# Macaron block on eight cores: layer 1's weight conversions to VectorE, normalisation to GpSimd, longer fillers, new orders of work

## The chip, the cores and the metric

The kernel runs on the 8 cores of one Trainium2 chip. The cores don't talk to each other: each computes its own eighth of the output. The metric is the device time in microseconds (us) of the slowest core, and lower is better.

## The reference, cut to what matters

The input is x, 4 batch entries of 1024 tokens with 128 features. The block is a feed-forward network (FFN), an attention and the same FFN again, each on the layer-normalised x and added to it:

```
x = x + 0.5 * ffn(layernorm(x))
x = x + attention(layernorm(x))
x = x + 0.5 * ffn(layernorm(x))

ffn(x):        h = concat([x, -x])
               h = 2 * relu(s0 * (h @ (k0 ? 1 : -1)))      # 256 -> 512
               h = 2 * relu(s1 * (h @ (k1 ? 1 : -1)))      # 512 -> 512
               h = s2 * (h @ (k2 ? 1 : -1))                # 512 -> 128
attention(x):  q, k, v = x Wq' + bq, x Wk' + bk, x Wv' + bv
               qk = q k'
               theta = 0.5 + 0.2 sigmoid(qk) + 0.15 tanh(qk) + 0.1 relu(qk)
               out = softmax(theta) v Wo' + bo
```

The FFN's weights k0, k1, k2 arrive as bytes (0 or 1) and stand for +1 and -1.

## The kernel before, in words

Core 2b + h owns the queries of half h of batch entry b: 512 tokens, in 4 tiles of 128. Keys and values need all 1024 tokens of the entry, so the first FFN is computed for both halves on each core. Its work is cut into **groups** of 256 tokens (two tiles): groups 0 and 1 are the core's own half, 2 and 3 the other half. Groups 4 and 5 are the own half again, in the second FFN.

Every fp32 operand of a large product is split in a high part, rounded by ScalarE, and a low part, the remainder, by VectorE; TensorE multiplies both parts and adds them in PSUM. For one group the FFN goes like this:

- TensorE transposes x (L993), ScalarE and VectorE split it into `xn_t` (`x_high`, `x_low`, L423 and L668).
- `layer_0(g, p)` (L1023): 4 matmuls of 256 columns for half p of the 512 hidden features. `h1_high` (ScalarE, L428) and `h1_low` (VectorE, L674) apply the relu and split.
- `layer_1(g, steps)` (L1032): a step (i, t) is 2 matmuls, for output block i and input block t; 16 steps are a group. They are written out one by one and woven between other work. The weights are `w1[:, t]`, converted from bytes by `middle_weights(t)`: t = 0 and 1 by VectorE (L643), t = 2 and 3 by GpSimd (L369, in the program's text of `pool`). `h2_high` and `h2_low` are again L428 and L674.
- `layer_2(g, steps)` (L1042), `ffn_out` (ScalarE, L437), `transpose_ffn` (L1062), `residual(g)` (VectorE, L685). The factor of a token (`token_factor`, GpSimd, L350 to L356) folds the layer norm of the FFN's input in, from `statistics` and `aggregate` (VectorE, L698 and L703).

Attention needs the normalised x itself. For each group GpSimd forms the deviation's reciprocal (`reciprocal_std`, L362 and L365), VectorE normalises two tiles (`normalise`, L708), and TensorE transposes them (`transpose_keys`, L1067). ScalarE and VectorE split the keys (`key_high`, `key_full`, `key_low`, L713). Then come `queries`, `values`, `scores(h, j)` (L1076: query tile j against the 512 keys of half h), the terms of theta (VectorE: `relu_max` L723, `shift_add` L728, `add_full` L733; ScalarE: `tanh_half` L456, `tanh_full` L460), `transpose_theta` (L1090), `exps` (L464) and `attend` (L1095). `save_half_0`, `denominator`, `join_halves` and `attention_out` put the two halves together.

At the start, `keep_warm(n, bank)` (L1101) issues n matmuls of zeros, 128 columns each: 17 ahead of the first transposes, 5 after `centred_weights`, 2 between the two groups of layer 0.

Nothing is scheduled at run time. Each engine has one queue, in the order in which the code is written, and waits on counting semaphores. `nth(ORDER, key)` turns a place in a list such as `AGGREGATES` into the count to wait for, so the lists at the top of the file must tell the order of the calls. A wait holds up everything behind it on that engine. A second table gives each result its PSUM bank (8 of them), and with it which reader must have finished before a bank is written again.

The DMA queues at the start: SyncE fetches x (groups 0, then 1), the scales, k1's blocks 2 and 3 (L304), x of groups 2 and 3, the attention's weights, k2 and the rest; ScalarE fetches k0 and k1's blocks 0 and 1.

Of the kernel before, what the change touches and what calls it, by code (L numbers as in the profile page):

```python
# [1347 lines left out]
```

## Time and profile before

| | |
|---|---|
| median of 3 runs | 74.58 us (74.13 to 74.79) |
| the profiled execution, device time | 74.49 us |
| its span on the slowest core (core 3) | 72.0 us |
| spans of the eight cores | 71.1 to 72.0 us |
| TensorE matmul busy | 65.3 us (91%), 503 instructions |
| VectorE busy | 53.4 us (74%) |
| ScalarE busy | 37.9 us (53%) |
| GpSimd busy | 18.2 us (25%) |

The span runs from the first to the last instruction of a core; the device time holds some 2.5 us more around it. PE is TensorE, DVE VectorE, ACT ScalarE, POOL GpSimd, SP SyncE. A matmul's own duration in the trace is longer than the distance to the next one, since they are pipelined; the rate is read from how long a row of them takes.

### The profile page before, as it was taken

To read this page: it belongs to the slowest core of one execution; us is meant where nothing else is said; L and a number is where in the kernel's file an instruction comes from. 1 tells how busy PE (TensorE), PEld (TensorE's weight loads), DVE (VectorE), ACT (ScalarE), POOL (GpSimd) and SP (SyncE) were. 2 spreads that over 40 slices of the span, in tenths; PEclk is the share of its full clock that TensorE was granted. 3 is DMA by queue.
4 is the path that set the end of the run, shared out by engine and by line. 5 is a ranking of instruction groups with operands and counts; after the bars stand their busy time and mean duration, and the time that the engine had idled before them with its cause. 6 is when DMAs were issued, how large, how long until landed. Compare 5 with 4: busy or idle time off the path is not lost.

```text
span 72.0 us, 1362 instructions; the slowest of 8 cores (71.1 to 72.0 us)
## 1 busy us (share of the span) xinstructions
PE 65.3 (91%) x503; PEld 60.6 (84%) x503; DVE 53.4 (74%) x162; ACT 37.9 (53%) x85; POOL 18.2 (25%) x45
## 2 busy tenths in 40 slices
PE   4899984999999999999997899599999999999950
PEld 4679974999999999998965569389999999999950
DVE  1034779972789466999999999999999875683460
ACT  0642626353572106586738999929983902923500
POOL 5300998807505154000440000000000000560000
PEclk9999999999999999999999999999999999999999
DMA  0949200000000000000000000000000000000003
GB/s 7 256 98 288 80 0 0 9 0 0 0 0 0 5 0 9 0 0 0 0 0 5 0 0 0 0 0 0 9 0 0 0 0 0 0 9 0 0 10 135
DMA packets 2248, 1.66 MB, mean 23 GB/s; under 512 B 322, under 2 KB 2114, under 8 KB 2242
## 3 DMA queue, kind: packets, MB, share of 16 engines
q1 hardware_dynamic: 1826, 1.31, 6.5%
q10 hardware_dynamic: 416, 0.26, 1.3%
q8 instruction: 4, 0.07, 0.4%
q14 instruction: 2, 0.02, 0.1%
HBM read 1.31 MB, written 0.26 MB: 22 GB/s over the span
## 4 chain that ended last, share of the span: by engine, by line
PE 61%; DVE 16%; DMA 7%; POOL 6%; ACT 3%; SPq 2%; issue 1%
PE bank L1032 31%; PE bank L1095 9%; DMA k_u<-k_dram 7%; POOL w L369 6%; DVE terms L723 5%; PE bank L1042 5%; PE bank L1023 5%; PE bank L1090 4%; DVE x_sb L685 3%; PE bank L1076 2%; PE bank L1062 2%; DVE terms L733 2%; DVE key_t L713 2%; DVE xn L708 1%; ACT tanh_f L460 1%; DVE terms L728 1%
## 5 line engine op out<-in xcount | busy, mean ns | idle before, releaser
L1032 PE MATMUL bank<-h,w 128*128 128x256 f32 x192 | 25.6, 280 | 1.2 <-POOL w L369 1.2
L1032 PEld LDWEIGHTS bank<-h,w 128*128 128x128 f32 x192 | 23.5, 188 | 1.6 <-POOL w L369 1.4
L674 DVE SCALAR_TENSOR_TENSOR h<-bank,h 128x512 fp32r<-128x512 f32 x24 | 15.9, 685 | 6.3 <-ACT h L428 6.2
L428 ACT ACTIVATE h<-bank 128x512 fp32r<-128x512 f32 x24 | 13.9, 600 | 11.1 <-PE bank L1032 5.9
L1095 PE MATMUL bank<-value,p_t 128*128 128x130 f32 x64 | 8.7, 281 | 0.9 <-ACT p_t L464 0.9
L1095 PEld LDWEIGHTS bank<-value,p_t 128*128 128x128 f32 x64 | 7.8, 190 | 1.6 <-ACT p_t L464 1.5
L350 POOL TENSOR_TENSOR token_scale<-mean_var,eps_mhalf 128x2 f32<-128x2 f32 x6 | 1.2, 195 | 29.7 <-DVE mean_var L703 29.7
L1023 PE MATMUL bank<-xn_t,w 128*128 128x256 f32 x48 | 8.5, 318 | 0.0
L1076 PE MATMUL bank<-key_t,query_t 128*128 128x512 f32 x24 | 7.2, 417 | 0.3 <-DVE key_t L713 0.3
L1023 PEld LDWEIGHTS bank<-xn_t,w 128*128 128x128 f32 x48 | 7.4, 225 | 0.0
L1042 PE MATMUL bank<-h,w 128*128 128x256 f32 x40 | 6.4, 283 | 0.0
L728 DVE SCALAR_TENSOR_TENSOR terms<-terms,row_max,tanh_h 128x512 f32<-128x512 f32 x8 | 5.8, 752 | 0.1
L464 ACT ACTIVATE p_t<-bank 128x512 f32<-128x512 f32 x8 | 4.8, 602 | 1.7 <-PE bank L1090 1.6
L369 POOL TENSOR_SCALAR w<-k_u,half_sign 128x512 fp32r<-128x512 uint8 x2 | 4.5, 2246 | 4.5 <-DMA k_u<-k_dram 4.5
L456 ACT ACTIVATE tanh_h<-bank 128x512 f32<-128x512 f32 x8 | 4.8, 609 | 1.4 <-DVE terms L723 1.2
L733 DVE SCALAR_TENSOR_TENSOR terms<-tanh_f,terms 128x512 f32<-128x512 f32 x8 | 5.5, 694 | 0.0
L423 ACT ACTIVATE xn_t<-bank 128x256 fp32r<-128x256 f32 x6 | 2.3, 386 | 5.7 <-PE bank L993 5.7
L1042 PEld LDWEIGHTS bank<-h,w 128*128 128x128 f32 x40 | 5.3, 188 | 0.0
L1076 PEld LDWEIGHTS bank<-key_t,query_t 128*128 128x128 f32 x24 | 4.0, 189 | 1.1 <-DVE key_t L713 0.7
L460 ACT ACTIVATE tanh_f<-bank 128x512 f32<-128x512 f32 x8 | 4.9, 625 | 0.0
L698 DVE BATCH_NORM_STATS2 stats<-x_sb 128x6 f32<-128x128 f32 x20 | 4.8, 280 | 0.1
L685 DVE SCALAR_TENSOR_TENSOR x_sb<-bank,token_scale,x_sb 128x128 f32<-128x128 f32 x10 | 3.0, 347 | 2.2 <-PE bank L1062 2.0
(84 smaller groups left out, 89.1 us busy)
## 6 DMA issues: line engine op xcount, KB each, us to landing
k_u<-k_dram ACTq DMA_DIRECT2D x2, 128.0 KB, 3.0
x_sb<-x_dram SPq DMA_DIRECT2D x2, 128.0 KB, 2.8
x_sb<-x_dram SPq DMA_DIRECT2D x1, 256.0 KB, 5.3
w_raw<-w_dram SPq DMA_DIRECT2D x1, 256.0 KB, 5.5
out_dram<-x_sb SPq DMA_DIRECT2D x2, 128.0 KB, 1.8
k_u<-k_dram SPq DMA_DIRECT2D x1, 128.0 KB, 5.1
k_u<-k_dram SPq DMA_DIRECT2D x1, 64.0 KB, 4.8
bo_wide<-bo_dram SPq DMA_DIRECT2D x1, 64.0 KB, 4.5
```

The costliest lines, as they stand in the source:

```text
L369: nc.gpsimd.tensor_scalar(w1[:, t, :, :], k1_u8[:, t, :].rearrange("p (m i) -> p i m", i=T2), 0.5, half_sign[:, 1:2], ALU.subtract, ALU.mu ...
L428: nc.scalar.activation(out_ap, z, ACT.Relu).then_inc(done, 1)
L460: nc.scalar.activation(tanh_f[:, place(h, j) % 4, :], score_ps(h, j), ACT.Tanh).then_inc(tanh_full_done, 1)
L674: nc.vector.scalar_tensor_tensor(out_ap, z, 0.0, high.bitcast(F32), ALU.max, ALU.subtract).then_inc(done, 1)
L685: last = nc.vector.scalar_tensor_tensor(x_sb[:, j, :], bank[FFN_T_BANK[g]][:, i * D:(i + 1) * D], token_scale[:, 2, g // 4, j:j + 1], x_sb ...
L728: nc.vector.scalar_tensor_tensor(terms[:, h, j, :], terms[:, h, j, :], row_max[:, h, j:j + 1], tanh_h[:, place(h, j) % 4, :], ALU.subtract ...
L733: nc.vector.scalar_tensor_tensor(terms[:, h, j, :], tanh_f[:, place(h, j) % 4, :], K_TANH / (K_SIGMOID / 2), terms[:, h, j, :], ALU.mult, ...
L1023: last = nc.tensor.matmul(bank[Z1_BANK[g][p]][:, i * PAIR:(i + 1) * PAIR], w0[:, 2 * p + i, :], xn_t[:, slot(g), part, :], start=(part == ...
L1032: last = nc.tensor.matmul(z, w1[:, t, i, :], h1[:, slot(g), part, t, :], start=(part == HI and bool(at & START)), stop=(part == LO and boo ...
L1042: last = nc.tensor.matmul(bank[Y_BANK[g]][:, 0:PAIR], w2[:, t, :], h2[:, slot(g), part, t, :], start=(part == HI and bool(at & START)), st ...
L1076: last = nc.tensor.matmul(out_ap, lhs(a), rhs(c), start=(n == 0), stop=(n == 2))
L1095: last = nc.tensor.matmul(att_ps(h, j), p_t[:, place(h, j) % 4, t * P:(t + 1) * P], value[:, h * NJ + t, :], start=(t == 0), stop=(t == NJ ...
```

## The change

Five edits, and no change in what is computed.

1. `middle_weights(2)` and `(3)` move from GpSimd to VectorE, next to `(0)`, ahead of the first `h1_low`; layer 1's first steps take blocks 2 and 3.
2. `normalise` moves from VectorE to GpSimd. GpSimd forms a shift, minus mean times the reciprocal, in two small operations, and then x times reciprocal plus shift for each tile.
3. The fillers are 24 ahead of the first transposes instead of 17, 3 instead of 5 after `centred_weights`, and none between the groups of layer 0.
4. On GpSimd the identity is made ahead of the other constants. TensorE waits for `x_low(0)` ahead of `transpose_pair(1)`, because both now use bank 3.
5. All orders and all PSUM banks are new. Groups 0, 1, 2, 3 replace 0, 1, 3, 2 in most lists.

```
-            def middle_weights(t):
-                nc.gpsimd.tensor_scalar(w1[:, t, :, :], k1_u8[:, t, :].rearrange("p (m i) -> p i m", i=T2), 0.5,
-                                        half_sign[:, 1:2], ALU.subtract, ALU.mult).then_inc(middle_pool, 1)
+            def normalise(g):
+                n = unit(g)
+                k = NORMALISED_POOL.index(g)
+                nc.gpsimd.tensor_tensor(shift[:, 0, n], mean_var[:, 1, n, 0], rstd[:, 1, n],
+                                        ALU.mult).then_inc(shift_step, 1)
+                pool.wait_ge(shift_step, 2 * k + 1)
+                nc.gpsimd.tensor_scalar(shift[:, 1, n], shift[:, 0, n], -1.0, None, ALU.mult).then_inc(shift_step, 1)
+                pool.wait_ge(shift_step, 2 * k + 2)
+                for j in TILES[g]:
+                    last = nc.gpsimd.tensor_scalar(xn[:, j, :], x_sb[:, j, :], rstd[:, 1, j:j + 1],
+                                                   shift[:, 1, j:j + 1], ALU.mult, ALU.add)
+                last.then_inc(normalised_pool, 1)
...
-            constants()
             identity()
+            constants()
-            pool.wait_ge(k1_in[1], 16)
-            pool.wait_ge(half_signs_done, 1)
-            middle_weights(3)
-            middle_weights(2)
...
+            reciprocal_std(1)
+            pool.wait_ge(reciprocal_stds, nth(RECIPROCAL_STDS, 1))
+            normalise(1)
+            token_factor(2)
+            pool.wait_ge(aggregates_done, nth(AGGREGATES, 2, 1))
+            reciprocal_std(2)
+            pool.wait_ge(reciprocal_stds, nth(RECIPROCAL_STDS, 2))
+            normalise(2)
...
-            def normalise(g):
-                for j in TILES[g]:
-                    last = nc.vector.tensor_scalar(xn[:, j, :], x_sb[:, j, :], mean_var[:, 1, j, 0:1],
-                                                   rstd[:, 1, j:j + 1], ALU.subtract, ALU.mult)
-                last.then_inc(normalised_dve, 1)
...
-            keep_warm(17, 7)
+            keep_warm(24, 7)
...
-            keep_warm(5, 7)
+            keep_warm(3, 6)
             pe.wait_ge(x_in[1], 16)
-            pe.wait_ge(s_kept, 1)
+            pe.wait_ge(x_low_done, nth(X_LOW, 0))
             transpose_pair(1)
...
-            pe.wait_ge(normalised_dve, nth(NORMALISED_DVE, 2))
-            transpose_keys(2)
...
+            pe.wait_ge(tanh_full_done, nth(TANH_FULL, 0, 1))
+            pe.wait_ge(normalised_pool, nth(NORMALISED_POOL, 2))
+            transpose_keys(2)
+            scores(0, 3)
+            pe.wait_ge(normalised_pool, nth(NORMALISED_POOL, 3))
+            transpose_keys(3)
+            pe.wait_ge(theta_done, nth(THETA, 0, 0))
+            transpose_theta(0, 0)
...
-SCORES = [(0, 0), (0, 1), (0, 2), (0, 3), (1, 0), (1, 1), (1, 2), (1, 3)]
+SCORES = [(0, 1), (0, 0), (0, 2), (0, 3), (1, 0), (1, 1), (1, 2), (1, 3)]
```

VectorE's queue at the start, before. `k1_u8` to `w1` is a conversion of layer 1's weights, `bank` to `xn_t` is `x_low`, `h1` is `h1_low`.

```order
L639 TENSOR_SCALAR w0<-bank_1,half_sign 128x256
L668 TENSOR_TENSOR xn_t<-bank_6,xn_t 128x256
L643 TENSOR_SCALAR w1<-k1_u8,half_sign 128x512
L674 SCALAR_TENSOR_TENSOR h1<-bank_2,h1 128x512
L674 SCALAR_TENSOR_TENSOR h1<-bank_0,h1 128x512
L643 TENSOR_SCALAR w1<-k1_u8,half_sign 128x512
L698 BN_STATS stats<-x_sb 128x6 x2
```

The same stretch of VectorE's queue now (lines are 13 higher in this part of the changed file):

```order
L652 TENSOR_SCALAR w0<-bank_7,half_sign 128x256
L711 BN_STATS stats<-x_sb 128x6 x2
L656 TENSOR_SCALAR w1<-k1_u8,half_sign 128x512
L681 TENSOR_TENSOR xn_t<-bank_3,xn_t 128x256
L656 TENSOR_SCALAR w1<-k1_u8,half_sign 128x512 x2
L687 SCALAR_TENSOR_TENSOR h1<-bank_1,h1 128x512
L687 SCALAR_TENSOR_TENSOR h1<-bank_6,h1 128x512
L656 TENSOR_SCALAR w1<-k1_u8,half_sign 128x512
```

Three conversions and a pair of statistics now stand ahead of the first `h1_low`, where one conversion stood.

GpSimd's queue, before, from the last reciprocals of the first FFN on:

```order
L362 TENSOR_TENSOR rstd<-mean_var,eps_mhalf 128x2
L365 TENSOR_TENSOR rstd<-rstd,eps_mhalf 128x2
L362 TENSOR_TENSOR rstd<-mean_var,eps_mhalf 128x2
L365 TENSOR_TENSOR rstd<-rstd,eps_mhalf 128x2
L350 TENSOR_TENSOR token_scale<-mean_var,eps_mhalf 128x2
```

GpSimd's queue now, for groups 2 and 3:

```order
L362 TENSOR_TENSOR rstd<-mean_var,eps_mhalf 128x2 [waits aggregates_done]
L365 TENSOR_TENSOR rstd<-rstd,eps_mhalf 128x2 [waits rstd_step]
L371 TENSOR_TENSOR shift<-mean_var,rstd 128x2 [waits reciprocal_stds]
L374 TENSOR_SCALAR shift<-shift 128x2 [waits shift_step]
L377 TENSOR_SCALAR xn<-x_sb,rstd,shift 128x128 [waits shift_step]
L377 TENSOR_SCALAR xn<-x_sb,rstd,shift 128x128
L362 TENSOR_TENSOR rstd<-mean_var,eps_mhalf 128x2 [waits aggregates_done]
L365 TENSOR_TENSOR rstd<-rstd,eps_mhalf 128x2 [waits rstd_step]
L371 TENSOR_TENSOR shift<-mean_var,rstd 128x2 [waits reciprocal_stds]
L374 TENSOR_SCALAR shift<-shift 128x2 [waits shift_step]
L377 TENSOR_SCALAR xn<-x_sb,rstd,shift 128x128 [waits shift_step]
L377 TENSOR_SCALAR xn<-x_sb,rstd,shift 128x128
```

Group 3's reciprocal now stands behind group 2's two tiles.

VectorE's queue at the start of attention, before. `xn` is `normalise`, `terms<-bank` `relu_max`, `terms<-terms` `shift_add`, `terms<-tanh_f` `add_full`, `key_t` `key_low`.

```order
L708 TENSOR_SCALAR xn<-x_sb,mean_var,rstd 128x128 x2
L703 BN_AGGR mean_var<-stats 128x2 x2
L719 TENSOR_TENSOR query_t<-bank_3,query_t 128x256
L723 TENSOR_SCALAR terms,row_max<-bank_1 128x512
L723 TENSOR_SCALAR terms,row_max<-bank_6 128x512
L708 TENSOR_SCALAR xn<-x_sb,mean_var,rstd 128x128 x2
L728 SCALAR_TENSOR_TENSOR terms<-terms,row_max,tanh_h 128x512
L723 TENSOR_SCALAR terms,row_max<-bank_2 128x512
L728 SCALAR_TENSOR_TENSOR terms<-terms,row_max,tanh_h 128x512
L713 SCALAR_TENSOR_TENSOR key_t<-bank_7,key_t 128x256
```

And now:

```order
L730 TENSOR_SCALAR terms,row_max<-bank_7 128x512
L716 BN_AGGR mean_var<-stats 128x2 x2
L730 TENSOR_SCALAR terms,row_max<-bank_2 128x512
L735 SCALAR_TENSOR_TENSOR terms<-terms,row_max,tanh_h 128x512
L730 TENSOR_SCALAR terms,row_max<-bank_0 128x512
L735 SCALAR_TENSOR_TENSOR terms<-terms,row_max,tanh_h 128x512
L740 SCALAR_TENSOR_TENSOR terms<-tanh_f,terms 128x512 x2
L735 SCALAR_TENSOR_TENSOR terms<-terms,row_max,tanh_h 128x512
L720 SCALAR_TENSOR_TENSOR key_t<-bank_6,key_t 128x256
```

Both `xn` pairs are gone from here, and 8 operations of 512 elements stand ahead of the first `key_low` of half 1, where 5 stood.

## Rows read from the trace of the kernel before

**Rows 1.** Spans and granted clock, two of the cores.

```profile
core 3: 72.0 us, clock 1.000
...
core 6: 71.1 us, clock 0.995
```

**Rows 2.** Chain that ended last, core 3, opening: start us, us, what.

```profile
2.01 5.06 DMA k_u<-k_dram
...
7.18 4.50 POOL w L369 x2
...
11.72 1.42 PE bank L1032 x10
```

**Rows 3.** Core 3, TensorE in order of time: start us, us, line, what.

```profile
0.98 1.99 PE L1101 MATMUL bank<-zeros 128*128 128x128 bf16 x17 [0.98 <-DVE zeros L626]
3.21 0.69 PE L993 MATMUL bank<-ident,x_sb 128*128 128x128 f32 x2 [0.24 <-DMA x_sb<-x_dram]
...
11.72 1.42 PE L1032 MATMUL bank<-h,w 128*128 128x256 f32 x10 [1.21 <-POOL w L369]
```

**Rows 4.** The same view: layer 0's second group on core 0, then on core 5.

```profile
8.11 1.99 PE L1023 MATMUL bank<-xn_t,w 128*128 128x256 f32 x8
...
7.72 1.17 PE L1023 MATMUL bank<-xn_t,w 128*128 128x256 f32 x8
```

**Rows 5.** Chain that ended last, core 0 (first row) and core 3 (the others).

```profile
6.41 1.71 PE bank L1023 x8
...
14.72 3.85 PE bank L1032 x34
18.58 0.45 PE bank L1023 x4
```

**Rows 6.** Core 3, VectorE in order of time, opening.

```profile
5.42 0.48 DVE L639 TENSOR_SCALAR w<-bank,half_sign 128x256 fp32r<-128x256 f32 x1 [0.41 <-PE bank L1004]
...
9.32 0.48 DVE L643 TENSOR_SCALAR w<-k_u,half_sign 128x512 fp32r<-128x512 uint8 x1
9.71 0.48 DVE L698 BATCH_NORM_STATS2 stats<-x_sb 128x6 f32<-128x128 f32 x2
```

**Rows 7.** Chain that ended last, core 3, start of attention.

```profile
35.63 0.51 DVE xn L708 x2
...
37.82 0.52 DVE xn L708 x2
...
40.18 0.76 DVE key_t L713 x2
```

**Rows 8.** Busy time of each engine by stretch, core 3.

```profile
40.00:46.20 6.20, 5.09 (x29) 3.56 (x27) 6.20 (x16) 5.97 (x14) 0.00 (x0) 1.00 0.00 0
```

**Rows 9.** Groups by form: busy us, mean ns of one, idle before.

```profile
L369 POOL TENSOR_SCALAR w<-k_u,half_sign 128x512 fp32r<-128x512 uint8 x2 | 4.5, 2246 | 4.5 <-DMA k_u<-k_dram 4.5
L728 DVE SCALAR_TENSOR_TENSOR terms<-terms,row_max,tanh_h 128x512 f32<-128x512 f32 x8 | 5.8, 752 | 0.1
L373 POOL TENSOR_SCALAR w<-k_u 128x512 fp32r<-128x512 uint8 x1 | 0.6, 620 | 0.1
L335 POOL TENSOR_SCALAR_AFFINE_SELECT ident<-ident 128x128 f32<-128x128 f32 x1 | 0.3, 293 | 0.1
L356 POOL TENSOR_SCALAR token_scale<-token_scale,ffn_scale 128x2 f32<-128x2 f32 x6 | 1.8, 297 | 0.6
```

**Rows 10.** Core 3, GpSimd in order of time.

```profile
36.37 0.20 POOL L362 TENSOR_TENSOR rstd<-mean_var,eps_mhalf 128x2 f32<-128x2 f32 x1 [1.10 <-DVE mean_var L703]
36.65 0.69 POOL L365 TENSOR_TENSOR rstd<-rstd,eps_mhalf 128x2 f32<-128x2 f32 x1
```

**Rows 11.** Core 3, TensorE: first scores of half 1, and the last attend's stretch.

```profile
40.99 0.97 PE L1076 MATMUL bank<-key_t,query_t 128*128 128x512 f32 x3 [0.28 <-DVE key_t L713]
...
56.65 1.06 PE L1095 MATMUL bank<-value,p_t 128*128 128x130 f32 x8
```

**Rows 12.** The two conversions on GpSimd, core 0.

```profile
6.38 4.01 POOL L369 TENSOR_SCALAR w<-k_u,half_sign 128x512 fp32r<-128x512 uint8 x2 [3.75 <-DMA k_u<-k_dram]
```

More of the change, by code:

```diff
@@ L793, in _ @@
             weight_shifts()
+            h1_low(1, 0)
+            dve.wait_ge(x_high_done, nth(X_HIGH, 3))
+            x_low(3)
+            statistics(3, 0)
+            dve.wait_ge(statistics_done, nth(STATISTICS, 3, 0))
+            aggregate(3, 0)
+            statistics(1, 0)
+            dve.wait_ge(h1_high_done, nth(H1_HIGH, 2, 1))
+            h1_low(2, 1)
+            h2_low(0, 0)
+            h1_low(2, 0)
             dve.wait_ge(h1_high_done, nth(H1_HIGH, 3, 1))
             h1_low(3, 1)
-            aggregate(3, 0)
-            x_low(2)
-            aggregate(2, 0)
-            dve.wait_ge(h2_high_done, nth(H2_HIGH, 0, 0))
-            h2_low(0, 0)
+            aggregate(1, 0)
+            statistics(2, 0)
+            bias_weights()
+            dve.wait_ge(h2_high_done, nth(H2_HIGH, 0, 1))
             h2_low(0, 1)
-            dve.wait_ge(h1_high_done, nth(H1_HIGH, 2, 1))
-            h1_low(2, 1)
+            h1_low(3, 0)
             dve.wait_ge(h2_high_done, nth(H2_HIGH, 1, 1))
@@ L880, in _ @@
             add_full(0, 0)
-            dve.wait_ge(scores_ps, nth(SCORES, 0, 3))
+            shift_add(0, 2)
+            dve.wait_ge(key_full_done, nth(KEY_FULL, 3))
+            key_low(3)
+            key_low(2)
             relu_max(0, 3)
+            dve.wait_ge(tanh_full_done, nth(TANH_FULL, 0, 2))
+            dve.wait_ge(shift_add_done, nth(SHIFT_ADD, 0, 2))
+            add_full(0, 2)
             dve.wait_ge(scores_ps, nth(SCORES, 1, 0))
             relu_max(1, 0)
-            dve.wait_ge(tanh_full_done, nth(TANH_FULL, 0, 1))
@@ L1232, in _ @@
-            scores(1, 1)
-            pe.wait_ge(exps_done, nth(EXPS, 0, 0))
-            attend(0, 0)
-            scores(1, 2)
-            pe.wait_ge(theta_done, nth(THETA, 0, 1))
-            transpose_theta(0, 1)
-            pe.wait_ge(exps_done, nth(EXPS, 0, 1))
+            pe.wait_ge(exps_done, nth(EXPS, 0, 0))
+            values(2, 1)
+            pe.wait_ge(key_low_done, nth(KEY_LOW, 2))
+            scores(1, 0)
+            pe.wait_ge(tanh_full_done, nth(TANH_FULL, 0, 2))
+            scores(1, 1)
@@ L1239, in _ @@
+            pe.wait_ge(value_done, nth(VALUE_OUT, 3))
+            scores(1, 2)
+            pe.wait_ge(theta_done, nth(THETA, 0, 2))
+            transpose_theta(0, 2)
+            pe.wait_ge(exps_done, nth(EXPS, 0, 1))
+            attend(0, 0)
+            values(2, 0)
+            pe.wait_ge(tanh_full_done, nth(TANH_FULL, 1, 0))
             attend(0, 1)
             scores(1, 3)
-            pe.wait_ge(half_0_saved, nth(SAVES, 0))
             pe.wait_ge(theta_done, nth(THETA, 1, 0))
+            pe.wait_ge(value_done, nth(VALUE_OUT, 2))
@@ L1243, in _ @@
             transpose_theta(1, 0)
-            pe.wait_ge(theta_done, nth(THETA, 0, 2))
-            transpose_theta(0, 2)
+            pe.wait_ge(exps_done, nth(EXPS, 0, 2))
+            attend(0, 2)
             pe.wait_ge(theta_done, nth(THETA, 1, 1))
```

717 lines of the change are left out of this document (348 added, 369 removed).

## The prediction

> **What bounds the kernel now.** I read the spans of all cores first, then the chain of waits, then each engine's instructions in order of time, last the groups by form and busy time by stretch. Core 3 is the slowest with 72.0 us, core 6 takes 71.1 [rows 1]. What core 3 loses, the chain shows at once: the bytes of layer 1's blocks 2 and 3 land at 7.07, GpSimd converts both in 4.50, and only at 11.72 does TensorE go on [rows 2], after 1.21 us with nothing to do [rows 3]. From there it is busy almost without a break until 33; ten matmuls of 256 columns take 1.42 with the tail, 34 take 3.85, so 0.113 us each [rows 2, 5].
>
> A second loss in the opening shows in the rate. Core 0's first layer-0 group takes 1.71 us for 8 matmuls, 0.214 each, against 0.113 later [rows 5]. These are TensorE's two levels, 1.2 and 2.4 GHz; in the opening I trust the distances, since the page prints full clock there too. Core 0's second group takes 1.99 with its tail, still the low level, core 5's takes 1.17, already the high one [rows 4]. So the rise comes before 7.7 us on one core and close to 10 on another. Before it, TensorE issued 17 fillers (0.98 to 2.97), stood until 3.21 and then did little for a while [rows 3].
>
> In attention the chain runs over VectorE. From 40.0 to 46.2 VectorE is busy for all 6.20 us, TensorE's weight loads for 3.56 [rows 8]. Two pairs of normalisation stand on that chain, 0.51 and 0.52 us [rows 7]. The last attend issues at 56.65 [rows 11], and from its end, 57.55, TensorE is full to within 0.6 us of the last result; from 56.65 to the span's end of 72.0 are 15.4 us, of which the output's transfer is the last part.
>
> **The change, opening.** I walk it on core 3. The 17 fillers take 1.99 with a tail of 0.3, so 0.105 each; 24 start their last at 0.98 + 23 x 0.105 = 3.40, and the first transposes start near 3.5 instead of 3.21: 0.3 late. That moves everything behind them, so VectorE's `first_weights` starts at 5.42 + 0.3 = 5.72 [rows 3, 6]. Behind it now stand, before the first `h1_low`: the statistics pair, conversion 0, `x_low(1)`, conversions 2 and 3. The conversion at 9.32 is followed at 9.71, so 0.39 each [rows 6]; first weights and statistics likewise 0.4, `x_low` 0.34. 5.72 + 0.4 + 0.4 + 0.39 + 0.34 + 2 x 0.39 = 8.03. The bytes land at 7.07, before they are asked for at 7.25. `h1_low` takes 0.69, and TensorE's first layer-1 step can issue at 8.75. Before, at 11.72, 4 layer-1 matmuls and 4 transposes were already behind it: 8 x 0.113 = 0.9. Like for like that is 9.65 against 11.72, **2.1 us** earlier, if the clock has risen by 6.2. If it rises only near 9.9, as on core 0, the 16 matmuls of layer 0 take 16 x 0.214 = 3.42 from 6.22 and end at 9.64; with 0.9 and about 0.15 for the first slow steps that is 10.7, **1.0 us** earlier. With eight cores and a metric that takes the slowest, one late core is enough, and the traced rises lie apart by 3 us. I take -1.0 and keep -2.1 as the good end. At the bad end the first conversions come late on VectorE and give half of it back: -0.5.
>
> The Trainium skill's page "TensorE: Matmul & The Clock Gate", section "Part 1: The HAM clock gate", says that the clock follows how busy the engine has been lately. By that rule fillers that run on until x is there would bring the rise forward on most cores, and the sum would be 1.1 us lower; that is the second rival below, priced from rows alone.
>
> **The first FFN.** The sum of TensorE's matmuls is the same but for the fillers, and TensorE was full here, so new orders can only lose. GpSimd's work on groups 0 and 1 ends, by the prices below, near when TensorE comes to `transpose_keys(1)`. I take 0, and up to +0.5.
>
> **Attention.** VectorE loses two pairs of normalisation on its chain: 0.51 + 0.52 = -1.03 [rows 7]. The price is on GpSimd. For a group it was reciprocal_std: 0.28 to the power, then 0.69 [rows 10]. Added are a wait of 0.1, a product of 0.20 and 0.08 to the next (like L362), a tensor-scalar of 0.30 [rows 9] and 0.1: in all 1.7 us, plus two tiles. **A tile of 128x128 on GpSimd is not in the trace.** From below: a quarter of the 620 ns of the 512-element operation is 0.16, and the affine select of 128x128 takes 0.29 [rows 9]. From above: the conversions take 2246 ns for 512, a quarter is 0.56 [rows 9], with a fixed part 0.75. I take 0.45, since all operations of that size but the byte-wise reordering one are near the lower row: 1.7 + 0.9 = 2.6 us a group.
>
> Groups 2 and 3 go one behind the other. In the late-clock case of the walk, group 2's aggregate is there at 33.7, its keys are normalised at 36.3, group 3's at 38.9. TensorE comes to group 3's transposes at about 37.7, after `scores(0, 3)`. So it stands 1.2 us, and behind that wait in its queue are `transpose_theta(0, 0)`, the values of group 3 and all scores of half 1. They start at about 41.2 (0.7 for the transposes, ScalarE's three key operations and two `key_low`, then the theta and value matmuls of the new order), as before at 40.99 [rows 11]. But VectorE has used the wait: ahead of its `key_low` stand 8 operations of 512 elements and not 5. Three of them at 0.66 apart (L728 lasts 752 ns with 0.09 of overlap) [rows 9] are 2.0 us of a chain on which VectorE was full [rows 8], and against that stands its own start 0.2 later. Followed to the end of attention, with TensorE's part of it at 0.45 for four transposes of theta and 0.9 for an attend, the last attend ends near 55.7 against 57.55: 1.9 earlier, of which 1.0 are the opening's. So this part is **-0.9**. Its ends: -1.5 where a tile takes 0.3 and TensorE waits less; +0.6 where a tile takes 0.75, which moves group 3 by four tiles, 1.2 us, and group 2's keys late as well.
>
> **The second FFN** has the same matmuls, and its lengths stay: 0, up to +0.3 for a worse weave at the end.
>
> **Sum.** 74.49 - 1.0 + 0 - 0.9 + 0 = 72.6 us for an execution like the profiled one, which lies 0.1 under the median of 74.58. I say 72.7. A measurement of this kernel can tell about 1% from no change.
>
> **Rivals.**
>
> *The clock rises early on all eight cores.* For it: the gap of 0.24 ahead of the transposes closes on most cores, and core 5 did rise by 7.7 [rows 3, 4]. Against: TensorE still waits for first weights and `x_low`. Then 74.5 - 2.1 - 0.9 = 71.5.
>
> *The gain is swallowed.* The new PSUM places make waits that the walk passed over, each a few tenths, or TensorE's first FFN loses what the opening gained. With -1.0 and +0.7 it is 74.2. For it: TensorE is full, so that each new wait counts. Against: the queues of VectorE and ScalarE have slack until 32.
>
> *Slower: GpSimd's normalisation is the new bound.* Place: `transpose_keys(3)`, with TensorE's whole queue behind it. Price: four tiles between group 2's aggregate and group 3's keys. Each 0.1 us more a tile costs 0.4. The sum of -1.9 is used up at 0.45 + 1.9 / 4 = 0.93 us a tile, and the kernel is slower by over 1% from 1.1. That is what a tile would take if it first stood for one of VectorE's operations of 0.66 us, 0.45 + 0.66: 74.5 - 1.9 + 2.6 = 75.2. For it: core 3's two conversions took 4.50 and core 0's 4.01 [rows 2, 12], under different work of VectorE. Against: a quarter of a microsecond each, not more.
>
> The Trainium skill's page "SBUF — State Buffer" gives a mechanism for this: VectorE, in operations with two inputs from SBUF, and GpSimd take turns at one pair of ports, and the later one is blocked for a whole operation. `shift_add` and `add_full` are of that kind and stand just beside groups 2 and 3. By that rule the sum would be the 75.2 above.
>
> *The change doesn't do what it says* in one point: longer fillers leave the clock where it was. That is the forecast's own case.
>
> **Chances.** Forecast, 72.0 to 73.5: 0.45. Early clock, 71 to 72: 0.18. Swallowed, 73.5 to 75: 0.25. Slower, GpSimd bound, above 75: 0.12. Faster by over 1%, below 73.8: 0.45 + 0.18 + 0.09 = 0.72. Within 1%: 0.17. Slower: 0.11. The range 71.2 to 74.8 leaves out the last rival and the edges.
>
> **What would show it.** Opening: no GpSimd instruction between the constants and `magnitudes`; first layer-1 matmul at 8.7 to 9.7 on every core and no idle time ahead of it. Clock: matmuls at 0.113 apart already in layer 0 on the cores that rise early. GpSimd: a tile near 0.45 us. TensorE idle ahead of `transpose_keys(3)` for 1 to 1.3 us, released by `xn`. VectorE without normalisation, and the last attend 2 us earlier. Wrong it would be if a tile takes over 0.9 us, if the first layer-1 step comes after 10.5, or if TensorE has more than 1 us of new idle time elsewhere.

## The result, and the profile after

The changed kernel takes **78.06 us** (median of 4 runs, 77.36 to 79.46) against 74.63 before (4 runs, 74.13 to 74.79): a ratio of 1.040, 95% interval 1.031 to 1.049. It is slower by 4%, and outside the predicted range. The profiled execution took 77.71 us, of which the slowest core spans 75.9. Ratios leave out disturbed runs, medians don't, so here and below the two can differ by up to a per cent, and a ratio rests on fewer runs than its median: on 2 of 4 for the changed kernel and f_before_conv, on 2 of 10 for e_dve4, on 5 of 10 for a_dve3.

Spans and granted clock after, three of the cores. Columns as in [rows 1]:

```profile
core 0: 73.3 us, clock 0.970
...
core 2: 75.9 us, clock 0.955
...
core 7: 75.3 us, clock 0.949
```

Every core is longer (73.3 to 75.9) and every core has a lower mean clock (0.948 to 0.970); before, the clocks were 0.994 to 1.000. The page of the changed kernel, core 2, shows where, as busy tenths in 40 slices of 1.9 us:

```profile
PE   4999299999999999999922699999999999999960
PEclk9999999999999999999999555699999999999999
```

In the middle of the program TensorE is busy for a fifth of two slices (38 to 41.7 us), and right behind that its clock stands at half.

**The opening came out near the forecast.** Core 2, TensorE and then VectorE in order of time, against [rows 3, 6]:

```profile
0.98 2.74 PE L1104 MATMUL bank<-zeros 128*128 128x128 bf16 x24 [0.98 <-DVE zeros L639]
...
5.79 2.33 PE L1026 MATMUL bank<-xn_t,w 128*128 128x256 f32 x16
9.47 0.51 PE L1035 MATMUL bank<-h,w 128*128 128x256 f32 x2 [1.35 <-DVE h L687]
```

```profile
7.94 0.88 DVE L656 TENSOR_SCALAR w<-k_u,half_sign 128x512 fp32r<-128x512 uint8 x2 [1.09 <-DMA k_u<-k_dram]
```

The bytes of layer 1 landed later here (7.92 us, not 7.07), and still the first layer-1 step issues at 9.47; on the other cores it is 8.2 to 8.7, and 9.8 and 9.9 on cores 1 and 7, whose clock rose late. Core 2 is not one of those: its 16 layer-0 matmuls take 2.33, at the upper level, and it is VectorE's wait for the bytes (1.09) that makes it late. So the idle time that the forecast excluded ahead of the first layer-1 step is there, 1.35 us on this core. The first scores start between 32.4 and 34.0 us over the cores, before between 34.4 and 35.4: the latest core is 1.4 us ahead at that place.

**GpSimd in attention.** The same core, groups 2 and 3 (the answer to [rows 10]): group 2's six operations, then group 3's.

```profile
34.23 0.20 POOL L362 TENSOR_TENSOR rstd<-mean_var,eps_mhalf 128x2 f32<-128x2 f32 x1 [2.98 <-DVE mean_var L716]
34.50 0.71 POOL L365 TENSOR_TENSOR rstd<-rstd,eps_mhalf 128x2 f32<-128x2 f32 x1
35.29 0.20 POOL L371 TENSOR_TENSOR shift<-mean_var,rstd 128x2 f32<-128x2 f32 x1
35.58 0.22 POOL L374 TENSOR_SCALAR shift<-shift 128x2 f32<-128x2 f32 x1
35.90 0.89 POOL L377 TENSOR_SCALAR xn<-x_sb,rstd,shift 128x128 f32<-128x128 f32 x2
36.75 0.20 POOL L362 TENSOR_TENSOR rstd<-mean_var,eps_mhalf 128x2 f32<-128x2 f32 x1
37.02 1.10 POOL L365 TENSOR_TENSOR rstd<-rstd,eps_mhalf 128x2 f32<-128x2 f32 x1
38.20 0.68 POOL L371 TENSOR_TENSOR shift<-mean_var,rstd 128x2 f32<-128x2 f32 x1
38.98 0.53 POOL L374 TENSOR_SCALAR shift<-shift 128x2 f32<-128x2 f32 x1
39.61 1.69 POOL L377 TENSOR_SCALAR xn<-x_sb,rstd,shift 128x128 f32<-128x128 f32 x2
```

Group 2 takes 36.79 - 34.23 = 2.56 us, as priced, 0.44 a tile. Group 3 is the same work and takes 41.30 - 36.75 = 4.55: its power 0.39 more, the product 0.48, the negation 0.31, the two tiles 0.80, together 2.0 us. An operation on two elements a partition goes from 0.20 to 0.68, so size is not what counts. VectorE at that time:

```profile
36.81 0.75 DVE L735 SCALAR_TENSOR_TENSOR terms<-terms,row_max,tanh_h 128x512 f32<-128x512 f32 x1
...
38.08 0.74 DVE L735 SCALAR_TENSOR_TENSOR terms<-terms,row_max,tanh_h 128x512 f32<-128x512 f32 x1
38.75 1.28 DVE L740 SCALAR_TENSOR_TENSOR terms<-tanh_f,terms 128x512 f32<-128x512 f32 x2
39.95 0.75 DVE L735 SCALAR_TENSOR_TENSOR terms<-terms,row_max,tanh_h 128x512 f32<-128x512 f32 x1
```

Lay the two side by side. The product ends at 38.20 + 0.68 = 38.88, VectorE's `shift_add` at 38.82; the negation ends at 39.51, VectorE's first `add_full` near 38.75 + 0.64 = 39.4. The small operations end with those of VectorE, and each of these reads two tiles in SBUF. Beside group 2, from 35.4 to 36.8, VectorE had read PSUM banks (`relu_max`).

**TensorE behind it**, core 2, the wait and what follows (against [rows 11]):

```profile
41.35 0.44 PE L1070 MATMUL bank<-ident,xn 128*128 128x128 f32 x2 [2.99 <-POOL xn L377]
...
44.97 4.16 PE L1079 MATMUL bank<-key_t,query_t 128*128 128x512 f32 x9
```

It stood 3.0 us on all eight cores, where 1.2 were forecast. The nine matmuls of scores behind it take 4.16 us. By the chain they are 3.81, 0.42 each; in a kernel whose clock stayed up, below, nine take 2.10, 0.23 each. The busy time by stretch, core 2 (window, its length, then busy us and instructions of PE, PEld, DVE, ACT, POOL, then the granted clock):

```profile
38.00:42.00 4.00, 1.01 (x8) 0.64 (x6) 2.70 (x6) 1.46 (x4) 3.03 (x5) 1.00 0.00 0
42.00:46.00 4.00, 3.41 (x16) 3.00 (x14) 1.97 (x5) 3.09 (x9) 0.00 (x0) 0.52 0.00 0
46.00:50.00 4.00, 4.00 (x18) 3.22 (x17) 2.84 (x8) 3.02 (x7) 0.00 (x0) 0.63 0.00 0
```

TensorE is busy for 1.01 of the 4 us to 42. Then its clock falls from 2.4 to 1.2 GHz, for most of the next 7 us, while it has a full queue. On cores 0 and 5 the low clock lasts about half as long (core 0: 0.51 from 41.5 to 45.0, 1.00 from 45.0), and they have the two shortest spans, 73.3 and 73.6. So the profile offers two causes that the forecast had in another size or not at all: a GpSimd slowed by VectorE, and a clock that falls in the gap.

### The profile page after: what moved, and what is told of

Read it like the earlier page. It is cut to its first block, busy times and chain, and to the rows that moved or that the text cites. A ratio compares the mean times of both kernels' runs of the same rounds, so it can differ in the third digit from the quotient of the medians.

```text
span 75.9 us, 1379 instructions; the slowest of 8 cores (73.3 to 75.9 us)
## 1 busy us (share of the span) xinstructions
PE 67.3 (89%) x506; PEld 62.8 (83%) x506; DVE 52.7 (69%) x156; ACT 37.8 (50%) x85; POOL 20.8 (27%) x59
## 4 chain that ended last, share of the span: by engine, by line
PE 70%; POOL 9%; DMA 8%; DVE 4%; issue 2%; ACT 2%; SPq 1%
PE bank L1035 31%; PE bank L1098 9%; DMA k_u<-k_dram 8%; PE bank L1079 6%; PE bank L1045 5%; PE bank L1026 5%; PE bank L1093 5%; POOL xn L377 3%; PE bank L1074 2%; POOL rstd L365 2%; PE bank L1055 2%; POOL shift L371 1%; PE bank L1070 1%; DVE w L656 1%; PE bank L996 1%
## 5 line engine op out<-in xcount | busy, mean ns | idle before, releaser
L1035 PE MATMUL bank<-h,w 128*128 128x256 f32 x192 | 26.2, 286 | 1.4 <-DVE h L687 1.4
L1035 PEld LDWEIGHTS bank<-h,w 128*128 128x128 f32 x192 | 24.1, 191 | 1.9 <-DVE h L687 1.7
L687 DVE SCALAR_TENSOR_TENSOR h<-bank,h 128x512 fp32r<-128x512 f32 x24 | 15.7, 684 | 6.8 <-ACT h L439 6.7
L1079 PE MATMUL bank<-key_t,query_t 128*128 128x512 f32 x24 | 8.9, 505 | 0.0
L1045 PE MATMUL bank<-h,w 128*128 128x256 f32 x40 | 7.1, 290 | 0.0
L1026 PE MATMUL bank<-xn_t,w 128*128 128x256 f32 x48 | 7.0, 288 | 0.0
L1026 PEld LDWEIGHTS bank<-xn_t,w 128*128 128x128 f32 x48 | 6.2, 190 | 0.3 <-DVE w L652 0.2
L1079 PEld LDWEIGHTS bank<-key_t,query_t 128*128 128x128 f32 x24 | 5.3, 243 | 0.9
L1045 PEld LDWEIGHTS bank<-h,w 128*128 128x128 f32 x40 | 5.7, 190 | 0.0
L1093 PE MATMUL bank<-ident,terms 128*128 128x128 f32 x32 | 5.4, 294 | 0.0
L1093 PEld LDWEIGHTS bank<-ident,terms 128*128 128x128 f32 x32 | 4.2, 154 | 0.7 <-DVE terms L740 0.2
```

Source lines behind the costliest of these rows:

```text
L687: nc.vector.scalar_tensor_tensor(out_ap, z, 0.0, high.bitcast(F32), ALU.max, ALU.subtract).then_inc(done, 1)
L1026: last = nc.tensor.matmul(bank[Z1_BANK[g][p]][:, i * PAIR:(i + 1) * PAIR], w0[:, 2 * p + i, :], xn_t[:, slot(g), part, :], start=(part == ...
L1035: last = nc.tensor.matmul(z, w1[:, t, i, :], h1[:, slot(g), part, t, :], start=(part == HI and bool(at & START)), stop=(part == LO and boo ...
L1045: last = nc.tensor.matmul(bank[Y_BANK[g]][:, 0:PAIR], w2[:, t, :], h2[:, slot(g), part, t, :], start=(part == HI and bool(at & START)), st ...
L1079: last = nc.tensor.matmul(out_ap, lhs(a), rhs(c), start=(n == 0), stop=(n == 2))
L1093: last = nc.tensor.transpose(theta_ps(h, j)[:, cols], terms[:, h, j, cols], ident[:])
```

## The experiments

All twelve runs, and the changed kernel, each beside the kernel before on the same chip. "Slowest core" and "median core" are medians over the runs of the largest and of the middle span.

| kernel | median us (runs) | before | ratio, 95% interval | slowest core | median core |
|---|---|---|---|---|---|
| changed kernel | 78.06 (4) | 74.63 | 1.040, 1.031-1.049 | 76.3 | 74.8 |
| b_hold | 74.66 (10) | 74.79 | 1.000, 0.995-1.005 | 72.9 | 72.3 |
| a_dve3 | 74.91 (10) | 74.79 | 0.998, 0.991-1.005 | 73.1 | 71.8 |
| e_dve4 | 75.73 (10) | 74.59 | 1.012, 1.005-1.018 | 73.4 | 72.1 |
| l_dve_stands | 76.82 (4) | 74.61 | 1.029, 1.021-1.038 | 75.1 | 73.3 |
| c_fill17 | 77.79 (4) | 74.79 | 1.038, 1.026-1.050 | 76.0 | 75.1 |
| d_before24 | 75.61 (5) | 74.79 | none | 73.2 | 71.3 |
| f_before_conv | 74.19 (4) | 74.59 | 0.985, 0.979-0.991 | 72.0 | 71.1 |
| g_before_conv24 | 73.84 (4) | 74.80 | 0.988, 0.982-0.994 | 71.7 | 70.3 |
| i_dve3_hold | **73.17** (6) | 74.59 | **0.977**, 0.972-0.982 | 71.4 | 70.6 |
| j_hold_fill17 | 73.85 (6) | 74.80 | 0.987, 0.981-0.993 | 72.0 | 71.1 |
| k_hold_swap | 73.20 (6) | 74.80 | 0.977, 0.971-0.983 | 71.4 | 70.5 |
| h_probe | 74.28 (1) | 74.59 | none | 72.3 | 71.5 |

The kernel before has a slowest core of 72.2 to 72.4 and a median core of 71.4 to 71.6 in these runs.

**b_hold: only the gap is filled.**

```
             scores(0, 3)
+            keep_warm(54, 6)
             pe.wait_ge(normalised_pool, nth(NORMALISED_POOL, 3))
```

> The changed kernel with 54 more matmuls of zeros between scores(0, 3) and the wait for group 3's normalised tiles, 54 x 0.056 = 3.0 us, about as long as the gap. GpSimd's chain and the wait stay. Theory (most of the loss is the clock): TensorE stays at its upper level, the nine score matmuls of half 1 take 0.217 each instead of 0.427, and the time falls from 78.1 to 75 to 76 us. Rival (the wait is the loss, the slow matmuls are hidden behind VectorE): 77.5 to 78.5 us.

Nothing but TensorE's clock should have changed, as the fillers give no result and GpSimd's rows stayed (product 0.69, tiles 1.68). The chain that ended last on core 5, then its busy time in the stretch of the gap:

```profile
38.31 3.03 PE bank L1104 x54
41.34 0.41 PE bank L1070 x2
...
44.14 2.10 PE bank L1079 x9
```

```profile
38.00:42.00 4.00, 4.00 (x62) 3.65 (x60) 2.65 (x6) 1.47 (x4) 2.97 (x5) 1.00 0.00 0
42.00:46.00 4.00, 3.41 (x21) 2.86 (x20) 3.08 (x8) 4.00 (x11) 0.00 (x0) 1.00 0.01 4
```

TensorE comes to group 3's keys as late as in the changed kernel, but no core's clock fell there in the profiled execution (in one other of the ten runs two cores have a mean of 0.98). 74.66 is even under the expected 75 to 76. 4.0% became 0.0%: **the fall was worth 3.0 us of the time, all of the loss against before.**

**a_dve3: group 3 alone goes back to VectorE**, after `relu_max(0, 2)`.

```
             relu_max(0, 2)
+            dve.wait_ge(reciprocal_stds, nth(RECIPROCAL_STDS, 3))
+            normalise(3)
             dve.wait_ge(tanh_half_done, nth(TANH_HALF, 0, 0))
```

> The changed kernel with one part undone: group 3 alone is normalised by VectorE again, behind relu_max(0, 2); groups 0 to 2 stay on GpSimd. Theory (group 3's 4.5 us on GpSimd open a gap of 3 us on TensorE, in which its clock falls): the gap shrinks to under 0.7 us, no matmul after 7 us runs at 0.427 us per 512 columns, and the time is 72.5 to 73.5 us, ratio 0.97 to 0.985. Rival 1 (the new order itself is worse, GpSimd's delay is hidden behind VectorE): 77 us or more. Rival 2 (the gap counts, the clock doesn't): 75 to 76 us.

Core 7, TensorE (two rows), and core 2's busy time behind the same two waits (last row):

```profile
39.37 0.44 PE L1077 MATMUL bank<-ident,xn 128*128 128x128 f32 x2 [0.45 <-DVE xn L720]
41.23 1.12 PE L1100 MATMUL bank<-ident,terms 128*128 128x128 f32 x4 [1.42 <-DVE terms L745]
...
40.00:44.00 4.00, 4.00 (x18) 3.72 (x18) 2.45 (x7) 2.65 (x6) 0.00 (x0) 0.57 0.00 0
```

The 3.0 us wait became two of 0.45 and 1.42, and the clock still fell, on five of eight cores. So the expected 72.5 to 73.5 us was missed: the wait did shrink as foreseen, the clock did not hold. The three with a clock of 0.994 or more span 70.9 to 71.8, the five with 0.967 to 0.977 span 71.6 to 73.4. The time is that of the slowest core, so the price is nearly always paid.

**e_dve4: all four groups on VectorE.**

> The changed kernel with all four groups normalised on VectorE (subtract and multiply in one operation a tile), GpSimd left with the reciprocal deviations alone. Theory (GpSimd's price is what made the change slow, in group 3 alone, since groups 0 to 2 are early enough): about the time of the kernel with group 3 alone on VectorE, 74.5 to 75.5, as groups 0 to 2 cost VectorE 0.5 us each where it has room or not. Rival (VectorE's load of the attention is the bound, and each half microsecond put on it is paid): 76 or more. Rival (GpSimd held VectorE up as well): 74 or less.

It is probably worse than a_dve3 (1.012, from 1.005 on, against 0.998, up to 1.005), though the ratio rests on two runs. Core 7's waits at the same two places are 0.79 and 1.43, its clock 0.52 from 44 to 48, its span 75.3; the two cores whose clock stayed at 0.99 span 70.2 and 70.6. The median of 75.73 is a little above the first theory's range. So GpSimd is probably worth having for the first groups. With it the first wait is 0.45 and not 0.79; whether that wait or VectorE's added work makes the difference is not shown.

**l_dve_stands: VectorE stands while GpSimd normalises group 3.**

```
             relu_max(0, 2)
+            dve.wait_ge(normalised_pool, nth(NORMALISED_POOL, 3))
             dve.wait_ge(tanh_half_done, nth(TANH_HALF, 0, 0))
```

> The changed kernel, with one wait added: VectorE starts shift_add(0, 0), and with it the four operations on the terms, only when GpSimd has normalised group 3. Theory (group 3's small operations took 0.68 and 0.53 instead of 0.20 and 0.22 us, and its two tiles 1.69 instead of 0.89, because they stood for VectorE's operations with two inputs in SBUF): after the power, which still lies beside shift_add(0, 1) and keeps its 1.1 us, group 3's operations take 0.20, 0.22 and 0.89 as group 2's, its keys are there 1.4 us after the power, near 39.7 instead of 41.3, and TensorE's gap ahead of its transposes is 1.2 to 1.5 us instead of 3.0. VectorE's four operations then start about 1.6 us later, which moves the loss behind the transposes, so the total need not fall: 75 to 77.5, less where the clock doesn't fall. Rival (group 3's operations are slow for another reason, such as ScalarE's or TensorE's traffic): 0.68, 0.53 and 1.69 stay, and the time is 78 or more.

Core 7, GpSimd, group 3:

```profile
36.33 1.12 POOL L365 TENSOR_TENSOR rstd<-rstd,eps_mhalf 128x2 f32<-128x2 f32 x1
37.52 0.19 POOL L371 TENSOR_TENSOR shift<-mean_var,rstd 128x2 f32<-128x2 f32 x1
37.81 0.22 POOL L374 TENSOR_SCALAR shift<-shift 128x2 f32<-128x2 f32 x1
38.12 0.88 POOL L377 TENSOR_SCALAR xn<-x_sb,rstd,shift 128x128 f32<-128x128 f32 x2
```

The power lies beside a `shift_add` and keeps its 1.12. Everything after it, with VectorE idle, has group 2's times to 0.01 us. This settles that VectorE's operations slowed group 3; which of them do it, the probe below shows. TensorE now stands 1.38 for the keys and 1.55 for theta. The clock fell on five cores and not on three, and core 7 beside core 3 shows what it costs at one place, the same nine matmuls:

```profile
43.95 3.71 PE L1080 MATMUL bank<-key_t,query_t 128*128 128x512 f32 x9
...
43.19 2.35 PE L1080 MATMUL bank<-key_t,query_t 128*128 128x512 f32 x9
```

The cores without a fall span 71.0 to 72.3, those with one 73.0 to 74.5.

**h_probe: twelve equal GpSimd operations beside VectorE's work**, in the kernel before.

```
+            pool.wait_ge(relu_max_done, nth(RELU_MAX, 1, 0))
+            for i in range(12):
+                nc.gpsimd.tensor_scalar(probe[:, i, :], ident[:], 2.0, 1.0, ALU.mult, ALU.add)
```

> The kernel before, with twelve extra GpSimd operations of one kind (a 128x128 tensor_scalar from the identity into a tile that nobody reads), started once VectorE has taken the maximum of scores(1, 0), so that they lie beside VectorE's own work of that stretch. Theory (a GpSimd operation stands still while VectorE runs an operation whose two inputs both lie in SBUF): those beside no such operation, or beside one that reads a bank of PSUM, take about one and the same short time (0.4 to 0.5 us for 128x128), and those that meet shift_add or add_full (128x512, 0.7 us) take 0.5 to 0.8 us more, ending 0.1 to 0.5 us after it. Rival (GpSimd is slowed by any VectorE work, in proportion to it): all of them take longer to the same degree. Rival (group 3's operations in the changed kernel took long for a reason of their own, such as another engine's or DMA traffic): all twelve take the short time. The total time isn't the point; the whole may be 0 to 2 us longer.

Core 0. First the twelve as a group (shortest, median and longest ns), then four of them in order of time, then the VectorE operations they meet:

```profile
L404 POOL TENSOR_SCALAR probe<-ident x12: 295/726/731, 41.4 to 47.7; 128x128 f32<-128x128 f32 x12
```

```profile
42.09 0.29 POOL L404 TENSOR_SCALAR probe<-ident 128x128 f32<-128x128 f32 x1
...
42.61 0.30 POOL L404 TENSOR_SCALAR probe<-ident 128x128 f32<-128x128 f32 x1
...
44.96 0.73 POOL L404 TENSOR_SCALAR probe<-ident 128x128 f32<-128x128 f32 x1
...
47.74 0.30 POOL L404 TENSOR_SCALAR probe<-ident 128x128 f32<-128x128 f32 x1
```

```profile
41.87 0.75 DVE L727 TENSOR_SCALAR_CACHE_REDUCE terms<-bank,row_max 128x512 f32<-128x512 f32 x1
...
42.61 0.83 DVE L732 SCALAR_TENSOR_TENSOR terms<-terms,row_max,tanh_h 128x512 f32<-128x512 f32 x1
...
44.76 1.47 DVE L737 SCALAR_TENSOR_TENSOR terms<-tanh_f,terms 128x512 f32<-128x512 f32 x2
...
47.54 0.74 DVE L727 TENSOR_SCALAR_CACHE_REDUCE terms<-bank,row_max 128x512 f32<-128x512 f32 x1
```

Beside an operation that reads a PSUM bank the probe takes 0.29 or 0.30; beside `shift_add` and `add_full` eight of them take 0.67 to 0.73, one for each VectorE operation and never two. One gets through: it starts at 42.61 together with a `shift_add` and takes 0.30, and there it is the `shift_add` that takes longer, 0.83. The one at 44.96 started 0.20 behind the first of VectorE's pair and ended at 45.69, when the second had just begun (44.76 + 1.47 / 2 = 45.5). The free price, 0.3, is less than the expected 0.4 to 0.5, and a met one costs 0.43 more, a bit under the expected 0.5 to 0.8. VectorE pays too: an `add_full` takes 0.77 beside a probe (at 46.84) and 0.68 with none (at 48.21).

**c_fill17 and d_before24: the fillers**, 17 instead of 24 in the changed kernel, 24 instead of 17 in the kernel before.

> The changed kernel with 17 instead of 24 fillers ahead of the first transposes. Theory (the longer fillers bring the first rise of the clock forward, worth up to 1 us in the opening, and have nothing to do with the fall at 40 us): the rise comes at 7 to 10 us on most cores instead of 4 to 6, the fall stays, time 78 to 79 us. Rival (the fillers decide nothing): the same rise times as with 24, 78.0 us.

> The kernel before with 24 instead of 17 fillers, nothing else. Theory (the clock rises earlier, but GpSimd's conversions, which end at 10.1 to 11.7 us, bind the opening on the slowest core): the rise moves to 4 to 7 us on most cores, TensorE idles longer ahead of layer 1, ratio 0.995 to 1.003. Rival (the slow clock bound the opening): ratio 0.985 or less.

In the changed kernel 17 or 24 makes no difference that can be told (1.038 and 1.040), where 78 to 79 us was expected for 17. In the kernel before, 24 fillers brought something that nobody expected: core 4's clock rose early and then fell again. Its chain:

```profile
7.45 4.03 POOL w L369 x2
11.48 0.04 issue
11.53 2.50 PE bank L1032 x10
```

The same ten matmuls took 1.42 before [rows 2]; from 11 to 14 us the granted clock is 0.50, after 3 us in which TensorE waited for GpSimd's conversions and was busy for 1.15. That core spans 73.2, the other seven 70.7 to 71.7. In four of the five runs one to three cores have a span of about 73 or more at a clock of 0.97, and those runs take 75.6 to 76.2; the fifth has none and takes 74.33.

**f_before_conv and g_before_conv24: the conversions alone on VectorE**, in the kernel before, with 17 and 24 fillers.

```
+            dve.wait_ge(k1_in[1], 16)
+            middle_weights(3)
             dve.wait_ge(h1_high_done, nth(H1_HIGH, 0, 1))
             h1_low(0, 1)
+            middle_weights(2)
```

> The kernel before with the one part that moves layer 1's conversions for layers 2 and 3 from GpSimd to VectorE, its 17 fillers, orders of VectorE's other work and normalisation left as they were. Theory (this part removes the wait for GpSimd in front of the tenth matmul of layer 1 and costs VectorE nothing that is waited for; it is the good part of the change): 0.5 to 1.5 us faster, 73.2 to 74.2. Rival (the opening is hidden by later waits, as the changed kernel's standstill in the attention suggests): within 0.4 us of before. Rival (VectorE's order is now the worse one): slower by 0.5 us or more.

> The kernel before with layer 1's conversions for layers 2 and 3 on VectorE, and 24 fillers instead of 17. In the kernel before with 24 fillers alone a clock that had risen early fell again while TensorE waited for GpSimd's conversions. Theory (that wait is gone here, so nothing is left for the clock to fall in): no fall at 8 to 14 us on any core, several cores rise at 4 to 7 us, and the time is 73.2 to 74.2, no worse than with 17 fillers (74.19, ratio 0.985). Rival (the early rise itself is what brings a later fall on): falls near 11 us on some cores and 75 or more.

This one edit makes the kernel 1.5% faster by the ratio, which rests on two runs (the medians are 74.19 against 74.59), and with 24 fillers 1.2% (73.84 against 74.80). With 24 fillers nothing fell at 8 to 14 us on any core, where d_before24 had one core at half clock from 11 to 14: without GpSimd's wait there is no gap to fall into. The median core is 0.8 us shorter than with 17 fillers, but the ratios are one (0.988 and 0.985), as the late cores set the time.

**i, j and k: the mended kernel.** Group 3 on VectorE as in a_dve3, and both gaps filled:

```
             scores(0, 3)
+            keep_warm(6, 6)
             pe.wait_ge(normalised_dve, 1)
             transpose_keys(3)
+            keep_warm(20, 4)
             pe.wait_ge(theta_done, nth(THETA, 0, 0))
```

> The changed kernel with group 3 normalised on VectorE, and TensorE's two gaps there filled: 6 fillers ahead of the wait for group 3, 20 ahead of the wait for theta(0, 0). Theory (what is left of the loss there is the clock that falls in the gap, on five of eight cores, at 1.5 to 2 us): no core falls at 39 to 44 us, and the time is 72.5 to 73.8, 1 to 2 us faster than before. Rival (the fillers lengthen the path by as much, as they run at the time that the work after them is ready): 74.5 to 75. Rival (the five cores were slow for the disturbance of the run and not for the gap): no change from the kernel without the fillers, 74.9.

> The kernel with group 3 normalised on VectorE and both gaps filled, with 17 fillers at the start instead of 24. Theory (24 fillers bring the clock's rise forward on most cores, but the time is that of the slowest core, and one or two cores rose near 9.6 us all the same and took 1.0 us longer than the rest): spans of nearly all cores near 71.6 instead of 70.6, the time 73.2 to 73.8, at most 0.5 over the kernel with 24 (73.17). Rival (the fillers are the opening's gain): 74.2 or more. Rival (they cost, since the first transposes start later): 72.9 or less.

> The kernel with group 3 normalised on VectorE and both gaps filled (24 fillers at the start), where VectorE adds tanh to the terms of (0, 0), which TensorE transposes first, ahead of those of (0, 1); 14 fillers instead of 20 in the second gap. Theory (TensorE's transposes of theta(0, 0) start 0.4 to 0.6 us sooner, and the chain behind them runs over them): 0.2 to 0.6 us faster, 72.6 to 73.0. Rival (VectorE's key_low of group 3 and the scores of half 1, which are as late as before, set the chain): 73.17 as before, within 0.2.

No core fell, and i_dve3_hold beats both kernels: 0.977 of before. Core 0, TensorE:

```profile
37.97 0.44 PE L1077 MATMUL bank<-ident,xn 128*128 128x128 f32 x2
38.25 1.28 PE L1111 MATMUL bank<-zeros 128*128 128x128 bf16 x20
39.84 0.66 PE L1100 MATMUL bank<-ident,terms 128*128 128x128 f32 x4 [0.31 <-DVE terms L745]
...
41.42 2.35 PE L1086 MATMUL bank<-key_t,query_t 128*128 128x512 f32 x9
```

26 fillers that compute nothing are worth 2.1% here. Two of its cores rose late (first layer-1 step at 9.9 to 10.0) and span 71.6 and 71.7, the other six 70.3 to 70.7: a late rise costs 1.0 us. With 17 fillers at the start (j) the median core is 0.5 us longer and the time 73.85 against 73.20 on the same chip for k; the intervals just overlap and k differs by its swap too, so 24 is only probably better. The swap brought nothing (0.977 both). On core 0 TensorE's transposes of theta start at 39.17 instead of 39.84, but `key_low` ends at 41.04 against 41.11, and the scores behind it are hardly earlier (41.10 and 41.42).

## Why the prediction was wrong

**The opening, -1.0: borne out.** The walk gave a first layer-1 step at 8.75 with an early clock and near 9.8 with a late one; the cores show 8.2 to 8.7, and 9.8 and 9.9, and one 9.5 because its bytes came late, which the walk had in time. Moving the conversions alone gives 1.2 to 1.5% by the ratios, 0.9 to 1.1 us, of which some 0.3 lie around the span. The latest core at the first scores is 1.4 ahead. The rival of an early clock on all cores didn't come about: cores 1 and 7 rose late. But the slowest core of the changed kernel, core 2, is the one with the late bytes; in the mended kernel it is a core whose clock rose late.

**The first FFN, 0: right** as far as the start of the scores shows it.

**Attention, -0.9: this is the step that failed**, in three parts.

- *The price of GpSimd's group.* It was 1.7 us plus two tiles at 0.45, 2.6 in all, and group 2 took 2.56. But it was put down for group 3 as well, whose neighbours on VectorE are `shift_add` and `add_full`. There it is 4.55, and the wait ahead of `transpose_keys(3)` 3.0 instead of 1.2. The rival "GpSimd's normalisation is the new bound" had this mechanism, but put its price on the tiles alone, up from 0.93 us a tile. A tile took 0.85. The power, the product and the negation of group 3 cost another 1.2 us, and what stands in a wait for one VectorE operation costs as much for two elements as for 128. The argument against it, "a quarter of a microsecond each, not more", came from conversions beside which VectorE's queue has only operations with one input in SBUF (`x_low` and `h1_low` read a bank as well, conversions and statistics one tile), so they could not show it. The Trainium skill's page "SBUF — State Buffer", section "Who interferes with whom", says that a VectorE instruction with two inputs in SBUF contends with a GpSimd instruction that reads SBUF, and one with at most one such input doesn't, outside VectorE's modes that use both pairs of ports. The probe agrees on both halves (0.73 and 0.30 us), and l_dve_stands shows it for the operations of this change. The prediction gave that rule 0.12, though the order of VectorE's queue beside GpSimd's was there to be read. Even that rival stopped at 75.2: the prediction's own sum with 2.0 us more for GpSimd is 74.5 - 1.9 + 2.0 = 74.6, near b_hold's 74.66, in part by luck, as the points on VectorE's relief and on the time around the span show. The way from there to 78.06 is the next point.
- *The clock had no step.* Each wait of TensorE was priced at its length. The forecast knew two levels and used them for the rise alone. The gap cost a second time, and more: 3.0 us of time, as b_hold shows. It was not for the large gap alone: with group 3 at VectorE's price (a_dve3) and at GpSimd's free one (l_dve_stands) five of eight cores still fell, behind two waits each time (0.45 and 1.42; 1.38 and 1.55). Whether the forecast's own single wait of 1.2 us would have been safe is not shown. The Trainium skill's page "TensorE: Matmul & The Clock Gate", section "Part 1: The HAM clock gate", says that the clock follows how busy the engine has lately been. The prediction quoted it for the rise only. It holds for the fall as well, and the trace agrees: TensorE was busy for 1.01 of 4 us, and its clock fell.
- *VectorE's relief.* The -0.9 counted 1.03 us of normalisation off VectorE's chain. The mended kernel puts one of the two pairs back, 0.5 us, and should still have had 0.4. But k_hold_swap, and on the same chip g_before_conv24 with the old attention, its conversions on VectorE too and 24 fillers, have median cores of 70.5 and 70.3 and slowest cores of 71.4 and 71.7. The new attention gave nothing in the spans, with the fall of the clock taken away. The waits themselves, 0.45 and 1.42 us, are still there under the fillers, and the forecast had 1.2 for them; how much of the relief they eat was not tried.

**The second FFN, 0: right.** From the last attend's issue to the span's end are 15.7 us (core 0 of i_dve3_hold: 54.93 to 70.6), before 15.4: within the +0.3 allowed.

**What lies around the span** was taken to stay at 2.5 us. It is 1.8 in the changed kernel and those made from it with GpSimd normalising, a gain of 0.6 to 0.7 that had no step either. Of the 0.6 us between g_before_conv24 (73.84) and k_hold_swap (73.20) 0.4 is this. Its cause is open, below.

**The sum with the measured sizes**, from the slowest cores: before 72.4; -1.0 for the opening and nothing for attention's orders, which is i_dve3_hold's 71.4; +1.5 for group 3's delay, b_hold's 72.9; +3.4 for the clock, 76.3. With -0.7 around the span that is 3.2 us slower than before; measured are 78.06 - 74.63 = 3.4. The clock's 3.4 is from medians of spans; by the ratios it is b_hold's 3.0. The 1.5 is worked out across two chips, and i_dve3_hold also has group 3 on VectorE, so it is the least certain of these.

## What to carry to other kernels

Before an operation is moved to GpSimd, write down which VectorE operations will run beside it, and count those with two inputs in SBUF: each GpSimd instruction that meets one takes that operation's length, however small it is itself. Price an idle gap of TensorE twice, once as the wait and once as the clock behind it, and where a gap can't be avoided fill it with matmuls of zeros into a free bank: it costs a line and here gave 4% in one kernel and 2% in another. The wait stays, only the clock is saved. When fillers at the start bring the rise forward, look for the first gap after them, since an early rise can be lost there.

## What the runs showed of the hardware

- The clock fell behind quite short waits: 0.45 and 1.42 us with some 0.4 us of transposes between them (a_dve3), on five of eight cores and not on the other three, which run the same instructions. What decides between them is not shown. The rise is as uneven: by the trace's clock records it came between 4.0 and 10.0 us over the cores of the changed kernel's profiled run.
- GpSimd's and VectorE's interference goes one operation for one: 0.30 us became 0.73, and VectorE's own 0.68 became 0.77. The operation that started first went through (a probe of 0.30 at 42.61, with the `shift_add` beside it at 0.83).
- Device time less the slowest span is 1.7 to 1.9 us in every run of the changed kernel and of a, b, c, i, j, k and l, and 2.0 to 2.6 in the runs of before, d and e; f and g have 2.2 in every run, the probe 2.0. The page's DMA section goes with it: the queue q14, of kind instruction, has 3 packets in the first family and in the probe, 2 in the others. That one causes the other was not tried.
